# Channel sums of squares as two fp32r passes, with a reordered head and end

**Trace summary.** The page is one execution under the profiler, slowest core; times in us unless marked ns, Lnnn a source line. Parts: engine busy times, 40 slices in busy tenths (PEclk is TensorE's granted clock), DMA queues, the critical chain, the costliest instruction groups (busy, mean ns, idle before and its releaser), DMA issues.

```text
span 2400.2 us, 26315 instructions
## 1 busy us (share of the span) xinstructions
PE 2292.6 (96%) x9876; PEld 1823.3 (76%) x9876; DVE 1856.8 (77%) x2208; ACT 1371.5 (57%) x1480; POOL 107.1 (4%) x108
## 2 busy tenths in 40 slices
PE   5879999999999999999999999999999999999995
PEld 4668787777877777777887778777787777877784
DVE  7888678787787878786878768787678787787755
ACT  4667535764367724776356753577535774377721
POOL 0000000000000000000000000000000000000000
PEclk8989999999999999999999999999999999999998
DMA  6687757657577657765587465956757766577642
GB/s 233 217 296 247 261 182 294 232 205 278 173 264 252 245 196 260 249 247 200 195 302 257 176 217 196 343 195 217 266 186 286 242 224 250 205 268 262 221 147 105
DMA packets 175086, 557.55 MB, mean 232 GB/s; under 512 B 32496, under 2 KB 40944, under 8 KB 141680
## 3 DMA queue, kind: packets, MB, share of 16 engines
q1 hardware_dynamic: 149808, 508.65, 59.1%
q10 hardware_dynamic: 25152, 47.21, 5.5%
HBM read 483.94 MB, written 71.74 MB: 232 GB/s over the span
## 4 chain that ended last, share of the span: by engine, by line
PE 47%; issue 32%; DVE 9%; DMA 6%; ACT 3%; POOL 2%; SPq 0%; ACTq 0%; POOLq 0%; DVEq 0%
PE products L657 16%; PE products L659 15%; PE products L660 15%; DMA xs<-in_x 3%; DMA bc<-r_dram 2%; DVE grp L1058 2%; POOL scal L966 1%; PE small L571 1%; DMA r_dram<-scal 1%; DVE grp L1072 1%; DVE a_lo L998 1%; DVE ystat L1081 1%; DVE grp L1024 1%; ACT grp L704 1%; ACT a_hi L727 1%
## 5 line engine op out<-in xcount | busy, mean ns | idle before, releaser
L657 PE MATMUL products<-a_hi,wr 128*128 128x512 f32 x3168 | 1254.8, 396 | 40.2 <-DVE grp L1033 20.2
L659 PE MATMUL products<-a_hi,wr 128*128 128x512 f32 x3168 | 1238.4, 391 | 0.0
L660 PE MATMUL products<-a_lo,wr 128*128 128x512 f32 x3168 | 1237.0, 390 | 0.0
L657 PEld LDWEIGHTS products<-a_hi,wr 128*128 128x128 f32 x3168 | 597.9, 189 | 227.5 <-issue 95.8
L998 DVE TENSOR_TENSOR a_lo<-grp,a_hi 128x1536 fp32r<-128x1536 f32 x288 | 505.3, 1754 | 317.3 <-ACT a_hi L727 310.0
L727 ACT ACTIVATE a_hi<-grp 128x1536 fp32r<-128x1536 f32 x288 | 426.8, 1484 | 512.0 <-DVE grp L1024 278.0
L660 PEld LDWEIGHTS products<-a_lo,wr 128*128 128x128 f32 x3168 | 597.4, 189 | 126.4
L659 PEld LDWEIGHTS products<-a_hi,wr 128*128 128x128 f32 x3168 | 597.9, 189 | 118.5
L743 ACT ACTIVATE grp<-grp,vec 128x512 f32<-128x512 f32 x384 | 284.2, 804 | 191.7 <-DVE grp L1058 191.6
L1058 DVE TENSOR_TENSOR grp<-grp,bc 128x1536 f32<-128x1536 f32 x128 | 220.9, 1751 | 70.6 <-DMA bc<-r_dram 70.5
L704 ACT ACTIVATE grp<-products,vec 128x512 f32<-128x512 f32 x384 | 235.0, 679 | 2.3 <-PE products L660 2.0
(11 more groups left out here) (100 smaller groups left out, 564.3 us busy)
## 6 DMA issues: line engine op xcount, KB each, us to landing
wr<-w_dram SPq DMA_DIRECT2D x249, 1152.0 KB, 8.7
grp<-in_x SPq DMA_DIRECT2D x64, 768.0 KB, 12.9
grp<-in_x SPq DMA_DIRECT2D x32, 1536.0 KB, 13.4
out<-grp ACTq DMA_DIRECT2D x60, 768.0 KB, 7.4
xs<-in_x SPq DMA_DIRECT2D x42, 512.0 KB, 8.5
bc<-r_dram SPq DMA_DIRECT2D x64, 256.0 KB, 5.1
xs<-in_L_conv_W SPq DMA_DIRECT2D x35, 384.0 KB, 14.5
sq<-in_L_conv_W SPq DMA_DIRECT2D x32, 384.0 KB, 12.7
```

What stands on the lines that cost most here:

```text
L657: nc.tensor.matmul(acc, hi, a_hi[:, a, c, :], start=(fresh and c == 0), stop=False, skip_group_check=True)
L659: nc.tensor.matmul(acc, lo, a_hi[:, a, c, :], start=False, stop=False, skip_group_check=True)
L660: mm = nc.tensor.matmul(acc, hi, a_lo[:, a, c, :], start=False, stop=(c == HALF - 1), skip_group_check=True)
```

**Starting point.**

| | before |
|---|---|
| time, median of 3 runs | 2401.62 us (2398.53 to 2402.31) |
| profiled execution's own time | 2401.93 us |
| its span | 2400.2 us |
| granted TensorE clock, mean | 0.985 |
| TensorE (PE) busy | 2292.6 us, 96% |
| VectorE (DVE) busy | 1856.8 us, 77% |
| ScalarE (ACT) busy | 1371.5 us, 57% |
| GpSimd (POOL) busy | 107.1 us, 4% |
| HBM, mean | 232 GB/s |

**Reference program.**

```python
h = jnp.transpose(_gn(x), (0, 2, 3, 1))
h = jnp.einsum('bhwc,oc->bhwo', h, W1) + b1
h = jax.nn.gelu(_layernorm(h, g1, beta1), approximate=False)
h = jnp.einsum('bhwc,oc->bhwo', h, W2) + b2
h = jax.nn.gelu(_layernorm(h, g2, beta2), approximate=False)
h = jnp.einsum('bhwc,oc->bhwo', h, W3) + b3
x = x + jnp.transpose(h, (0, 3, 1, 2))
v = _gn(x)
se = jnp.einsum('bc,oc->bo', v.mean(axis=(2, 3)), W) + b
x = x + v * hardsigmoid(se)[:, :, None, None]    # clip(se / 6 + 0.5, 0, 1)
```

**Modification.** The channel sum of `sqsum` was one f32 matmul. Now ScalarE makes its high part in fp32r, VectorE the low part, and TensorE sums both in two fp32r passes; the first tile's sum stands one plane earlier and the second tile's at the start of step 4 in place of step 3. The second tile's `normalise` stands behind the block sum `add(n, 1)`, and the DMAs of its row one step later; with them the loads of the residual and of x in the fifth job. In the head x's statistics come first. At the end ScalarE copies the spread means to SBUF in plain order for the dot products, VectorE scales four planes and ScalarE two, and each plane is stored by one DMA, on the queue of SyncE or of ScalarE. The declarations of the new semaphores are left out.

```diff
@@ -125,7 +125,7 @@
     if n > 0 and fast(n - 1):
-        found += [(2, 2, ("ln0", n - 1)), (3, 1, ("ln1", n - 1))]
+        found += [(2, 1, ("ln0", n - 1)), (4, 0, ("ln1", n - 1))]
     if r == 5:
@@ -143,7 +143,7 @@
 W2_PIECES = ["W11", "W12", "W22", "S1", "S3", "S2", "S4"]
-W2_TURN = {(0, 7, 1): (0, 1), (1, 1, 0): (2, 3), (1, 3, 2): (4, 5), (1, 4, 1): (6, 7), (1, 5, 1): (8, 9),
+W2_TURN = {(0, 7, 1): (0, 1), (1, 1, 2): (2, 3), (1, 3, 2): (4, 5), (1, 4, 1): (6, 7), (1, 5, 1): (8, 9),
            (1, 6, 2): (10, 11)}
@@ -151,6 +151,7 @@
 STAGES = 4
+END_DVE = 4
 N_W2 = 3 * FAST
@@ -188,6 +189,9 @@
         sqsum = sb("sqsum", [P, TILES, TOK])
+        ss_hi = sb("ss_hi", [P, TOK], F32R)
+        ss_lo = sb("ss_lo", [P, TOK], F32R)
+        ones_r = sb("ones_r", [P, 1], F32R)
         bc = sb("bc", [P, TILES, TOK])
@@ -491,9 +498,10 @@
                             store_rstd(n - 1, 0)
-                            turn_var(n - 1, 1)
                             spread_rstd(n - 1, 0)
                         if k == 4:
+                            turn_var(n - 1, 1)
+                        if k == 5:
                             store_rstd(n - 1, 1)
@@ -519,9 +527,9 @@
                         load_residual(2 * q)
-                    if (r, k) == (4, 4):
+                    if (r, k) == (4, 5):
                         load_residual(2 * q + 1)
-                    if (r, k) == (4, 5) and nxt:
+                    if (r, k) == (4, 6) and nxt:
                         load_x(2 * q + 2)
@@ -544,16 +552,12 @@
-            for o in range(T):
-                if o < HALF:
-                    sp.wait_ge(out_ready, T * (B - 1) + o + 1)
-                else:
-                    sp.wait_ge(out2_ready, o - HALF + 1)
-                for tile in range(TILES):
-                    sp.dma_start(out_v[B - 1, :, o:o + 1, tile * TOK:(tile + 1) * TOK],
-                                 grp[:, place(PAIRS - 1, "Yb"), tile, o:o + 1, :]).then_inc(end_stored, 16)
+            for o in range(END_DVE):
+                sp.wait_ge(out_ready, T * (B - 1) + o + 1)
+                sp.dma_start(out_v[B - 1, :, o, :].rearrange("p (a n) -> p a n", a=TILES),
+                             grp[:, place(PAIRS - 1, "Yb"), :, o, :]).then_inc(end_stored, 16)
             wait_stored(sp, B - 1)
-            sp.wait_ge(end_stored, 16 * T * TILES)
+            sp.wait_ge(end_stored, 16 * T)
@@ -567,8 +571,10 @@
                 claim("small", ln_read, 2 * fasts(n) + tile + 1)
-                pe.wait_ge(sq_used, 4 * fasts(n) + tile + 3)
-                nc.tensor.matmul(small[0:1, :], ones[:, 0:1], sqsum[:, tile, :], start=True, stop=True).then_inc(ln_made, 1)
+                pe.wait_ge(ss_high, 2 * fasts(n) + tile + 1)
+                nc.tensor.matmul(small[0:1, :], ones_r[:], ss_hi[:], start=True, stop=False)
+                pe.wait_ge(ss_low, 2 * fasts(n) + tile + 1)
+                nc.tensor.matmul(small[0:1, :], ones_r[:], ss_lo[:], start=False, stop=True).then_inc(ln_made, 1)
@@ -669,12 +675,12 @@
                 mm.then_inc(wt_ready, 1)
+            gx_sum(0, 0)
+            gx_sum(0, 1)
             for m in range(2):
...
                 nc.tensor.matmul(small[:, 0:1], ones[:], wmean[:, 8 + m:9 + m], start=True, stop=True).then_inc(b_made, 1)
-            gx_sum(0, 0)
-            gx_sum(0, 1)
             for n in range(JOBS):
@@ -725,6 +731,12 @@
                 nc.scalar.activation(a_hi[:, m % OPS], operand(n, j), ACT.Copy).then_inc(hi_ready, 1)
+
+            def ln_high(n, tile):
+
+                act.wait_ge(sq_used, 4 * fasts(n) + tile + 3)
+                wait(act, ln_made, 2 * fasts(n) + tile)
+                nc.scalar.activation(ss_hi[:], sqsum[:, tile, :], ACT.Copy).then_inc(ss_high, 1)
@@ -831,6 +843,7 @@
                             square(n - 1, 3)
+                            ln_high(n - 1, 0)
                         if n == 0:
@@ -838,17 +851,18 @@
                             ln_var(n - 1, 0)
+                            ln_high(n - 1, 1)
                         if r == 2 and q > 0:
...
                     if k == 3:
-                        if late:
-                            ln_var(n - 1, 1)
                         high(n, 4)
...
                         high(n, 5)
+                        if late:
+                            ln_var(n - 1, 1)
                         copy_out(n, 1)
@@ -895,10 +909,14 @@
                             square(n - 1, 3)
-                    if r == 4 and k in (2, 3):
-                        ln_var(n - 1, k - 2)
+                            ln_high(n - 1, 0)
+                    if r == 4 and k == 2:
+                        ln_var(n - 1, 0)
+                        ln_high(n - 1, 1)
                     if k == 3:
                         high(n, 3)
+                    if r == 4 and k == 4:
+                        ln_var(n - 1, 1)
                     if r == 4 and k in (4, 5):
@@ -923,25 +941,30 @@
                 act.dma_start(vec[:, n, :], v.rearrange("(p t) -> p t", p=P)).then_inc(vec_loaded, 16)
-            for tc in range(HALF + 1):
+            for tc in range(T):
                 take_row(tc)
             high_w1(0)
-            for tc in range(HALF + 1, T):
-                take_row(tc)
-            high_w1(1)
             prep(0, 0)
             high(0, 0)
+            high_w1(1)
             high(0, 1)
...
                     job_plain(n)
+            act.wait_ge(mean_made, 1)
+            act.wait_ge(xstat_ready, 12 * B)
+            nc.scalar.activation(xs[:, 0:C].rearrange("p (j t) -> p t j", t=T),
+                                 products[:].rearrange("p a b -> p (a b)")[:, 0:C].rearrange("p (t j) -> p t j", t=T),
+                                 ACT.Copy).then_inc(mean_copied, 1)
             act.wait_ge(gate_ready, B)
-            for o in range(HALF, T):
+            for o in range(END_DVE, T):
                 t = grp[:, place(PAIRS - 1, "Yb"), :, o, :]
...
                     .then_inc(out2_ready, 1)
+                act.wait_ge(out2_ready, o - END_DVE + 1)
+                act.dma_start(out_v[B - 1, :, o, :].rearrange("p (a n) -> p a n", a=TILES), t).then_inc(end_stored, 16)
@@ -1037,8 +1060,6 @@
                 dve.wait_ge(sq_ready, 4 * fasts(n) + no + 1)
-                if first:
-                    wait(dve, ln_made, 2 * fasts(n) + tile - 1)
                 part = sq[:, no % 2]
@@ -1051,6 +1072,13 @@
                 dve.nop(nofuse=True).then_inc(sq_step, 1)
+
+            def ln_low(n, tile):
+
+                dve.wait_ge(ss_high, 2 * fasts(n) + tile + 1)
+                wait(dve, ln_made, 2 * fasts(n) + tile)
+                nc.vector.tensor_tensor(ss_lo[:], sqsum[:, tile, :], ss_hi[:].bitcast(F32), ALU.subtract) \
+                    .then_inc(ss_low, 1)
@@ -1251,6 +1279,7 @@
                 low(n, 2)
+                t_sum(n, 3)
                 s_sum1(2, "S3", "W11", "W21", ALU.subtract)
@@ -1298,6 +1327,8 @@
                     if k == 2:
+                        if late:
+                            ln_low(n - 1, 0)
                         t_sum(n, 3)
@@ -1308,6 +1339,8 @@
                     if k == 3:
+                        if late:
+                            ln_low(n - 1, 1)
                         if r == 0:
@@ -1325,12 +1358,12 @@
                             normalise(n - 1, 1)
-                            normalise(n - 1, 2)
                     if k == 6:
                         add(n, 1)
+                        low(n + 1, 0)
                         if late:
+                            normalise(n - 1, 2)
                             normalise(n - 1, 3)
-                        low(n + 1, 0)
                         if r == 0:
@@ -1368,7 +1402,9 @@
                     if k == 3:
-                        if r == 5:
+                        if r == 4:
+                            ln_low(n - 1, 1)
+                        else:
                             gn_var(1, im)
@@ -1417,40 +1453,40 @@
+            x_stats_here(0, 0)
             centre1(0)
-            x_stats_here(0, 0)
+            x_stats_here(0, 1)
             centre1(1)
+            x_stats_here(0, 2)
             centre1(2)
-            x_stats_here(0, 1)
-            centre1(3)
-            low_w1(0)
             dve.wait_ge(vec_loaded, 8 * 16)
...
                 nc.vector.reduce_sum(wmean[:, 8 + m:9 + m], bias[m], AX.X).then_inc(bstep, 1)
+            x_stats_here(0, 3)
+            gn_mean_x(0)
+            centre1(3)
             centre1(4)
-            x_stats_here(0, 2)
             centre1(5)
+            gn_spread(0, 0)
+            low_w1(0)
+            gn_var(0, 0)
             for m in range(2):
...
                 nc.vector.tensor_scalar(bias[m], bias[m], mean, None, ALU.add).then_inc(bstep, 1)
-            x_stats_here(0, 3)
-            gn_mean_x(0)
-            s_sum1(0, "S1", "W21", "W22", ALU.add)
-            low_w1(1)
-            gn_spread(0, 0)
-            gn_var(0, 0)
-            s_sum1(1, "S2", "S1", "W11", ALU.subtract)
```

(17 more changed lines are left out.)

**Outcome.** Slower: a run takes 2.0% more time than it did.

| | before | after |
|---|---|---|
| time, median | 2400.86 us | 2449.49 us (2448.05 to 2451.82) |
| ratio to before, 95% interval | | 1.0204 (1.0187 to 1.0222) |
| span of the profiled execution | 2400.2 us | 2450.1 us |
| granted TensorE clock, mean | 0.985 | 0.973 |
| TensorE busy | 2292.6 us, 96% | 2285.5 us, 93% |

The account below looks back on a forecast made before the run. The prediction took TensorE to bound the kernel and summed 2401.6 - 37 (sums) - 10 (block-sum waits) + 6 (new waits) - 2 (end) = 2359 us, rounded, with a range of 2342 to 2380 us.

Parts of the forecast that it names:

- TensorE bounds the kernel, so what leaves its queue leaves the time: Whole kernel: TensorE hardly stands still between first and last product, so work removed from its queue shortens the time.
- Two passes save 0.49 to 0.69 us of TensorE for each sum: Channel sum of each tile, 64 times: two fp32r passes replace one f32 sum, 31 to 44 us less, taken as 37.
- Moving the normalise removes 10 us of waits for the block sum: Second tile's normalise behind VectorE's block add: removes 10 us of TensorE's 20.2 us of waits in 15 places.
- TensorE would wait 0.1 us at the first sum, 6 us in all: First sum's earlier place: 0.1 us wait typically; with later reciprocal roots and load of x, 6 us of new waits.
- The end saves 2 us, the head nothing: End: dot products reading SBUF in plain order, less a ScalarE copy, and fewer stores save 2 us; head counted as nothing.
- The way to the other side: every sum waits 1.4 us for its parts, 2443 us: Every sum waits for both new parts, 90 us in all against 49 us saved: 2443 us; chance of slower 0.04.

**Why the prediction was wrong.**

The forecast was 2359 us, 42 us faster; the kernel became 49 us slower, 2449.49 us (ratio 1.0204). Differences in us are taken from the ratios to the kernel before, timed beside each kernel, times 2400 us.

**The main cause** is the order of VectorE's work in steps 5 and 6 of a job. The change moved the second tile's first normalise behind a block sum and, in the same lines, the low part of the next job's first operand ahead of the two normalises. VectorE takes its work in order. With these lines alone put on the kernel before, it stood 2.00 us at that low part until ScalarE had made the high part, and then had both normalises (1.7 us each) still to do before the block sum that frees PSUM for TensorE's next step. Counted from the start of the low part of the job's last operand, that sum ended after 13.9 us, before the change after 11.8 us. TensorE's waits for block sums went from 20.2 to 40.2 us, and the kernel took 2435.13 us, 36.5 us over before; with the normalise moved and the low part left behind both normalises, those waits fell to 6.6 us and the kernel took 2392.2 us, 5.8 us under before. In the changed kernel, putting this low part back alone took off 22.6 us of the 49 (2433.58 us), the largest piece that a run took off by one move; the rest of the loss has other causes.

**A second cause** is the first tile's sum, one plane too early for its parts. TensorE stood at the sums for 61.7 us. With the low part put back, moving this sum to its old place took off another 10.6 us. Where nothing else was put right the same move gained only 2 us, within the noise, and two planes later than in the change the kernel even lost 26 us: the waits turned up again at block sums and at ScalarE's copies. With one f32 sum at the changed places and no parts the kernel took 2435.94 us, 12.5 us less than the change, so there the two passes cost more than the 45 us of TensorE's time that they save.

**The rest**: with both put right the kernel took 2422.84 us, still 16 us over before where the forecast wanted 42 us less. This rest was not separated by runs, so its cause stays open. The trace of that kernel shows candidates: the two parts of a sum lengthen VectorE's and ScalarE's orders by 0.7 and 0.6 us each, copies out of PSUM come later on ScalarE (TensorE waited 27.2 us for them in 14 places), with the row of variances now ahead of one of them, and the rows for the normalise land late (VectorE waited 114.2 us for them against 70.5 us before). The first pair, in which the change also moved work on the weights, stayed 5 us longer than before (328.2 against 323.0 us).

Point by point:

- *TensorE bounds the kernel, so what leaves its queue leaves the time.* This is the step under all others, and it failed. TensorE was busy 96% of the span, but the second and third job of each pair took 46.8 and 47.9 us in the mean, where TensorE's own work in them (seven steps of 6.12 us and two sums of 1.17 us) is 45.2 us; in what they took beyond that TensorE waited, over the whole kernel 20.2 us for VectorE's block sums and 11.2 us for small operands from VectorE. Of the four jobs with sums only the fourth and fifth ran at TensorE's own pace. The forecast put nothing in its sum for a longer chain, and in the changed kernel that chain set the second to fourth job: 49.0, 49.9 and 48.1 us, where seven steps and two sums in two passes (0.47 us each) are 43.8 us. The Trainium skill, "Perfetto Trace Analysis", section "Identifying the Most-Contended Engine", warns that matmul busy is no good measure of how close TensorE is to its roofline; here the 96% hid something else too, since it is a mean over jobs with different limits.
- *Two passes save 0.49 to 0.69 us of TensorE for each sum.* The mechanism held and the size was a little low: a step with an unwaited f32 sum took 1.17 us more than one without, with two passes 0.47 us more, so 0.70 us saved, 45 us in 64 sums. But it reached the end only where TensorE was the limit: the fifth job became 0.9 us shorter, the second to fourth together 7.1 us longer.
- *Moving the normalise removes 10 us of waits for the block sum.* Wrong in sign: 36.5 us lost when done alone. The step that failed is that it looked at the normalise and left out the low part moved in the same lines. The gain it described is real where the low part stays: the waits for the block sum fell by 13.6 us, from 20.2 to 6.6 us, step 6 from 7.15 to 6.47 us, and the kernel gained 5.8 us.
- *TensorE would wait 0.1 us at the first sum, 6 us in all.* It waited 36.8 us for high parts and 24.9 us for low parts, and step 2 grew by 3.2 us in 21 jobs. The slack was read from one job, and that was no typical one. There the square sum ended 6.0 us after the job's start; in the kernel before it ended at 7.6 us in five of the seven fourth jobs, and at 7.2 us in their mean, in the changed kernel at 9.0 us, as VectorE also came later out of the job before. The length of the chain behind it was right (2.6 us forecast, 2.5 us measured); its start was 3 us off. Many of these waits were followed by TensorE's half clock (0.65 granted in the 4 us behind one of them), which the forecast left out: behind the first pair it stood for 51 us in place of 7 us, some 22 us of time by an estimate from these two figures, and the mean clock of the run fell from 0.985 to 0.973.
- *The end saves 2 us, the head nothing.* The end gained 1.5 us: the six dot products fell from 7.14 to 4.49 us in the chain, and ScalarE's new copy ahead of them took 1.52 us. In the head, the new order with x's statistics first brought the first product from 37.9 to 33.8 us, 4.1 us that the forecast put at nothing; the two kernels that kept the old head reached it at 38.0 and 37.7 us.
- *The way to the other side: every sum waits 1.4 us for its parts, 2443 us.* Its time is near the measured one by chance. Not every sum waited 1.4 us: behind the first pair the first sums of three jobs waited 1.8 to 3.2 us, those of the fifth job 0.6 us or less and the second sums nothing, and the largest single piece of the loss came from the low part's place.

The end of the changed kernel in its chain of waits (start us, us, what), for the fifth point:

```profile
2430.88 1.52 ACT xs L958
...
2433.31 4.49 DVE grp L1512 x11
```

**What to carry to other kernels.**

Before crediting a saving on the busiest engine, compare each stage's time with that engine's own work in it; where the stage takes longer, a chain of other engines sets it, and a saving there buys little while each operation added to the chain is paid. And read a slack from the same place in many stages, not in one. In an in-order queue the place of an operation is the place of its wait: work that is ready belongs ahead of an operation whose input another engine still makes. When a wait at one place is removed and turns up elsewhere, look for the order behind both, and try the undo of each moved line by itself.

**What the runs showed of the hardware.**

A sum over 128 partitions of 512 f32 columns cost TensorE 1.17 us as one f32 matmul (recorded as two of 0.59 us) and 0.47 us as two fp32r matmuls. Making its two fp32r parts took 0.61 us on ScalarE and 0.69 us on VectorE, together more than the 0.70 us that TensorE saved.

Waits of 1.8 to 3.2 us at the first sum of a job were followed by the half clock in 14 of 21 jobs, and in the other 7 they were not. Behind 2.06 and 0.66 us of waiting, 13 matmuls fitted into 4 us where 19 did at full clock.

On VectorE an operation that stood 2.00 us for its input held up two others whose inputs were there.
